# Reordering the preparation of a delta-rule recurrence: angles to GpSimd, values before queries, gate biases through PSUM

**Profile.** One profiled execution on the slowest core, in us unless ns is written; L12 is line 12 of the kernel. 1 busy time (PEld: TensorE's weight loads), 2 busy tenths in 40 slices (PEclk: granted clock), 3 DMA queues, 4 the chain that ended last, 5 costly groups with the idle time before them and its releaser, 6 DMA issues.

```text
span 623.8 us, 14542 instructions
## 1 busy us (share of the span) xinstructions
PE 570.7 (91%) x4722; PEld 490.6 (79%) x4722; DVE 458.6 (74%) x1367; ACT 427.5 (69%) x1033; POOL 369.8 (59%) x395
## 2 busy tenths in 40 slices
PE   6999999999999999989999799999965988799996
PEld 6788999689995899949999557977744756577885
DVE  8654568855678557776310889899999999998946
ACT  4275568556675467735677479899988898896433
POOL 5553056700576015743546412686999999998974
PEclk9699999999999999979999999887978998899989
DMA  8965652146421663125331200000000000000002
GB/s 271 312 245 88 169 106 62 52 50 177 75 65 49 89 154 70 52 53 75 74 60 43 75 0 1 2 2 2 0 1 2 0 2 1 1 2 2 2 3 68
DMA packets 104123, 39.86 MB, mean 64 GB/s; under 512 B 85906, under 2 KB 96178, under 8 KB 103922
## 3 DMA queue, kind: packets, MB, share of 16 engines
q1 hardware_dynamic: 98018, 29.34, 21.3%
q0 software_dynamic: 4480, 9.30, 4.4%
q10 hardware_dynamic: 1552, 0.30, 0.2%
HBM read 20.32 MB, written 18.59 MB: 62 GB/s over the span
## 4 chain that ended last, share of the span: by engine, by line
PE 52%; POOL 19%; DVE 13%; ACT 8%; issue 4%; DMA 3%; POOLq 0%; DVEq 0%; ACTq 0%; SPq 0%
PE PS L2396 18%; PE PS L2381 17%; POOL W1s L894 8%; POOL two_planes L812 5%; DVE W2s L1434 3%; POOL wide L816 2%; ACT W1s L1994 2%; PE PS L2296 2%; DMA wraw<-in_L_attn_Wo_dram 2%; PE PS L2763 1%; PE PS L2335 1%; POOL two_planes L815 1%; PE PS L2780 1%; PE PS L2325 1%; PE PS L2648 1%
## 5 line engine op out<-in xcount | busy, mean ns | idle before, releaser
L776 POOL DMA_INDIRECT sorted_x<-xrow,pos x93 | 90.4, 972 | 128.1 <-DVE pos L1249 70.6
L2396 PE MATMUL PS<-W2s,wide 128*128 x992 | 139.4, 284 | 0.0
L2381 PE MATMUL PS<-wide,swt 128*128 128x128 f32 x992 | 131.8, 276 | 1.2 <-DVE wide L1314 1.1
L2396 PEld LDWEIGHTS PS<-W2s,wide 128*128 128x128 f32 x992 | 126.7, 191 | 0.5
L2381 PEld LDWEIGHTS PS<-wide,swt 128*128 128x128 f32 x992 | 121.0, 192 | 2.0 <-DVE swt L1308 1.3
L1774 ACT ACTIVATE wide<-PS 128x512 f32<-128x512 f32 x124 | 73.2, 590 | 41.9 <-PE PS L2381 40.6
L1782 ACT ACTIVATE xrow<-PS,tags 128x144 f32<-128x144 f32 (+1 forms) x124 | 46.9, 378 | 41.8 <-PE PS L2396 40.0
L1994 ACT ACTIVATE W1s<-W1s,ab 128x128 f32<-128x128 f32 x168 | 51.3, 397 | 5.5 <-DVE W1s L1581 5.2
L1317 DVE STREAM_TRANSPOSE wide<-wide 128x128 f32<-128x128 f32 x116 | 33.4, 301 | 29.3 <-DMA wide<-sorted_x 28.4
L894 POOL TENSOR_TENSOR W1s<-W1s,kT 128x1024 f32<-128x1024 f32 x21 | 50.0, 2386 | 8.2 <-DVE W1s L1581 7.0
L781 POOL DMA_INDIRECT results<-xrow,pos x31 | 31.0, 1002 | 36.5 <-ACT xrow L1782 24.9
(11 more groups left out here) (434 smaller groups left out, 1330.1 us busy)
## 6 DMA issues: line engine op xcount, KB each, us to landing
wide<-sorted_x SPq DMA_DIRECT2D x224, 32.0 KB
sorted_x<-wide SPq DMA_DIRECT2D x9, 520.0 KB, 3.5
W1s<-in_L_ffn_W_dram SPq DMA_DIRECT2D x1, 4096.0 KB, 20.8
sorted_x<-wide SPq DMA_DIRECT2D x1, 2015.0 KB, 12.2
sorted_x<-xrow,pos POOLq DMA_INDIRECT x109, 2.5
sorted_x<-wide SPq DMA_DIRECT2D x3, 455.0 KB, 3.7
xres<-in_L_attn_x_dram SPq DMA_DIRECT2D x4, 256.0 KB, 4.8
xrow<-results SPq DMA_DIRECT2D x4, 256.0 KB, 4.1
```

Of the source, the lines that this page charges most:

```text
L776: pool.indirect_dma_start(xs_dram[l + 1][:, :], bass.IndirectOffsetOnAxis(ap=pos[:, t:t + 1], axis=0), xrow[:, t % NR, 0:XW], None).then_i ...
L2381: m = pe.matmul(PS[:, 2 + n, f * P:(f + 1) * P], w1st[:, (c - 1) % WB, f * P:(f + 1) * P], xring[:, (c - 1) % R, :], start=True, stop=True)
L2396: m = pe.matmul(PS[:, 4 + n, 0:w], hTs[:, n, f * P:(f + 1) * P], W2s[:, f * YW:f * YW + (E - 1) * NF + w][:, bass.ds(w2, w)], start=(f == ...
```

**Timings so far.**

| what | before |
|---|---|
| median of 3 runs | 622.03 us (622.0 to 624.67) |
| profiled execution, own time | 625.56 us |
| span of the profile | 623.8 us |
| busy: PE, DVE, ACT, POOL | 570.7, 458.6, 427.5, 369.8 us |
| first conv of VectorE starts | 360.27 us |
| sine and cosine done by ScalarE | 376.62 us |
| sixth and last conv ends | 390.60 us |
| first instruction of turn 0 on VectorE | 400.00 us |
| the same of turn 1 | 403.90 us |
| the same of turn 2 | 408.74 us |

**Task.**

```
ctrl = hidden @ W_ctrl + b_ctrl          # ug, ang, cand, q, k, v, a, be, og
q, k, v = heads(dwconv_silu(.))          # 4 taps, 16 heads of 8
q, k = q / |q|, k / |k|
cos_a, sin_a = cos(ang_in), sin(ang_in)
alpha, beta = sigmoid(a_in), sigmoid(be_in)
step: rot = rotation of the 2x2-mixed vector by ang;  vec = u * rot + (1-u) * cand
      delta = v - S.k ;  S = alpha * S + beta * k (x) delta ;  read = S.q
out = (concat[rms(reads), rms(vec)] @ W_out + b_out) * sigmoid(og_in)
# afterwards: top-1 router over 8 experts (logits = x @ router_w.T), added to the stream
```

**Modification.** GpSimd takes over from other engines: the first two steps of the angles' reduction (from VectorE), the four cosine parts and the two sine parts of the maps (from ScalarE), and the squares of the queries. Its sum of the key lengths is cut in halves around part of this. ScalarE reads the angles' bank before it loads the silu table, takes the root of the key lengths before the sixth silu and the tanh, and evacuates queries inside the turns. Values are the second of the three convolutions, queries the third. The gates' bias is put into PSUM by a matmul, the gate matmuls run in four short groups, and the tanh reads PSUM directly in four pieces, in place of VectorE's addition. The logits of the second router and the first candidate plane are computed ahead of the query chunks. The diff, cut:

```diff
     SUMS_AT = {SCALED_AT[2 * n + 1] + 1: n for n in range(NT)}
     SELT_AT = 6
     QUERY_EPS_AT = 4
-    SQUARES_OF_Q = 2
     VEC_AT = 8
     VSTEPS = C - 13
     VPER = 4
 
-    JOBS = (("angles0", 7), ("angles1", 0), ("k0", 1), ("k1", 7), ("k2", 0), ("k3", 1), ("q0", 7), ("v0", 1), ("q1", 0), ("q2", 6),
-            ("q3", 1), ("cand00", 4), ("cand01", 5), ("v1", 6), ("cand10", 4), ("cand11", 5), ("v2", 6), ("u00", 4), ("u01", 5),
+    JOBS = (("angles0", 7), ("angles1", 0), ("k0", 1), ("k1", 7), ("k2", 0), ("k3", 1), ("v0", 7), ("v1", 0), ("cand00", 4), ("cand01", 5),
+            ("q0", 6), ("q1", 0), ("q2", 4), ("q3", 5), ("cand10", 4), ("cand11", 5), ("v2", 6), ("u00", 4), ("u01", 5),
             ("v3", 6), ("u10", 4), ("u11", 5))
     JOB_BANKS = [bank for name, bank in JOBS]
     JOB_EV = {name: n + 1 for n, (name, bank) in enumerate(JOBS)}
...
                 step(pool.tensor_tensor(ysum[:, :, 0:n], yprod[:, :, 0, 0:n], yprod[:, :, 1, 0:n], ALU.add))
                 return pool.tensor_tensor(y0[:, :, stride // 2::stride], ysum[:, :, 0:n], z, ALU.add)
 
-            def squared_lengths():
-                pool.wait_ge(sq_ready, NG)
-                sq = key_squares.rearrange("p (m i) -> p m i", i=HD)
+            def squared_lengths(g0, g1):
+                pool.wait_ge(sq_ready, g1)
+                m = slice(g0 * SB * HP, g1 * SB * HP)
+                sq = key_squares.rearrange("p (m i) -> p m i", i=HD)[:, m, :]
                 step(pool.tensor_tensor(sq[:, :, 0:4], sq[:, :, 0:4], sq[:, :, 4:8], ALU.add))
                 step(pool.tensor_tensor(sq[:, :, 0:2], sq[:, :, 0:2], sq[:, :, 2:4], ALU.add))
-                pool.tensor_tensor(nstd, sq[:, :, 0], sq[:, :, 1], ALU.add).then_inc(len_ready, 1)
+                return pool.tensor_tensor(nstd[:, m], sq[:, :, 0], sq[:, :, 1], ALU.add)
+
+            def squared_queries(b):
+
+                half = slice(b * S, (b + 1) * S)
+                pool.wait_ge(post_ready, 2 * B + 1 + b)
+                pool.tensor_tensor(query_squares[:, half], post[2][:, half], post[2][:, half], ALU.mult).then_inc(sq_ready, 1)
+
+            def cosine(n):
+
+                return pool.tensor_scalar(cos_part[n], cosp, n2wblk[:, n:n + 1], wblk[:, n:n + 1], ALU.mult, ALU.add)
+
+            def sine(i):
+
+                return pool.tensor_scalar(mpl[:, 0, i, :], sinp, nwblk[:, 2 * i + 1:2 * i + 2], None, ALU.mult)
 
             def plane_summed(i):
 
-                pool.wait_ge(sincos, 4)
-                pool.wait_ge(cos_ready, 4 + i)
                 step(pool.tensor_tensor(mpl[:, 0, i, :], mpl[:, 0, i, :], cos_part[2 * i], ALU.add))
 
+            pool.wait_ge(pa_ev, 2)
+            step(pool.tensor_scalar(kp, angp, 1.0 / TWO_PI, ROUND, ALU.mult, ALU.add))
+            pool.tensor_scalar(kp, kp, ROUND, None, ALU.subtract).then_inc(ang_red, 1)
             pool.wait_ge(sincos, 2)
-            pool.tensor_tensor(cosp, cosp, cosp, ALU.mult).then_inc(cos_ready, 1)
-            squared_lengths()
+            step(pool.tensor_tensor(cosp, cosp, cosp, ALU.mult))
+            cosine(1).then_inc(cos_ready, 1)
+            cosine(3).then_inc(cos_ready, 1)
+            squared_lengths(0, 2)
+            sine(0)
+            sine(1)
+            cosine(0)
+            step(cosine(2))
+            plane_summed(0)
+            squared_lengths(2, NG).then_inc(len_ready, 1)
             pool.wait_ge(ab_ready, 1)
             pool.tensor_scalar(ab[:, :, :], ab[:, :, :], 0.5, 0.5, ALU.mult, ALU.add).then_inc(ab_ready, 1)
             pool.wait_ge(ab_ready, 2)
             pool.wait_ge(unit_ready, 1)
             binv = abraw[:, :, 0:HP]
-            step(pool.tensor_tensor(binv, ab[:, :, HP:2 * HP], nstd.rearrange("p (t h) -> p t h", t=C), ALU.mult))
             for tt in (slice(0, KB), slice(KB, C)):
+                step(pool.tensor_tensor(binv[:, tt, :], ab[:, tt, HP:2 * HP], nstd.rearrange("p (t h) -> p t h", t=C)[:, tt, :],
+                                        ALU.mult))
                 pool.tensor_tensor(bKc[:, tt, :, :], Kc[:, tt, :, :],
                                    binv[:, tt, :].unsqueeze(3).to_broadcast([P, tt.stop - tt.start, HP, HD]),
                                    ALU.mult).then_inc(bk_ready, 1)
             pool.tensor_tensor(Kc[:, KB:C, :, :], Kc[:, KB:C, :, :],
                                nstd.rearrange("p (t h) -> p t h", t=C)[:, KB:C, :].unsqueeze(3).to_broadcast([P, C - KB, HP, HD]),
                                ALU.mult).then_inc(bk_ready, 1)
-            plane_summed(0)
 
             def plane_scaled(r, i):
 
...
                 pool.wait_ge(planes_ready, r + 1)
 
...
                                        ALU.mult).then_inc(r_ready, 1)
                 if t < VEC_AT:
-                    if t == 2:
+                    if t == 1:
+                        squared_queries(1)
+                    elif t == 2:
                         plane_summed(1)
                     elif t == 4:
                         plane_scaled(0, 0)
...
                 n, b = k // B, k % B
                 o = post[n].rearrange("p (b t) -> p b t", b=B)[:, b, :]
                 dve.wait_ge(conv_in_ready, HALF * (k + 1))
-                step(dve.tensor_tensor(o[:, 0:K - 1], o[:, 0:K - 1], edge[:, n, 0:K - 1], ALU.subtract))
+                if k > 2:
+                    for a in range(K - 1):
+                        e = dve.tensor_scalar(o[:, a:a + 1], o[:, a:a + 1], edge[:, n, a:a + 1], None, ALU.subtract)
+                    step(e)
+                else:
+                    step(dve.tensor_tensor(o[:, 0:K - 1], o[:, 0:K - 1], edge[:, n, 0:K - 1], ALU.subtract))
                 for j in range(K - 2, -1, -1):
                     a = K - 1 - j
...
                 conv(k)
                 if k == 1:
-                    dve.wait_ge(pa_ev, 2)
-                    step(dve.tensor_scalar(kp, angp, 1.0 / TWO_PI, ROUND, ALU.mult, ALU.add))
-                    step(dve.tensor_scalar(kp, kp, ROUND, None, ALU.subtract))
+                    dve.wait_ge(ang_red, 1)
                     step(dve.scalar_tensor_tensor(out=angp, in0=kp, scalar=-TWO_PI_HI, in1=angp, op0=ALU.mult, op1=ALU.add))
                     step(dve.scalar_tensor_tensor(out=angp, in0=kp, scalar=-TWO_PI_LO, in1=angp, op0=ALU.mult, op1=ALU.add))
                     dve.tensor_scalar(angp, angp, PI_DOWN, -PI_DOWN, ALU.min, ALU.max).then_inc(ang_red, 1)
             turn_plane(1)
-            dve.wait_ge(pd_mm, 4)
-            for q in range(HS):
-                for k in range(2):
-                    half = part_rows(k)
-                    o = dve.tensor_tensor(abraw[part_rows(q), k * C // 2:(k + 1) * C // 2, :].rearrange("p t (n h) -> p t n h", n=2),
-                                          PS[half, 6, :].rearrange("p (t n q h) -> p q t n h", n=2, q=HS, h=HP)[:, q, :, :, :],
-                                          abbias[half, q, :].rearrange("p (n h) -> p n h", n=2).unsqueeze(1)
-                                          .to_broadcast([DP, C // 2, 2, HP]), ALU.add)
-            o.then_inc(pd_ev, 1)
+            turn_plane(3)
             dve.wait_ge(conv_done, 3 * B)
 
             def key_scales():
...
                                               nstd[:, t * HP:(t + KB) * HP].unsqueeze(2).to_broadcast([P, KB * HP, HD]), ALU.mult))
 
-            turn_plane(3)
             key_scales()
-            dve.wait_ge(pa_ev, JOB_EV["q0"])
+            dve.wait_ge(pa_ev, JOB_EV["v0"])
             loaded = next_keys(0)
             dve.wait_ge(consts1, 4)
...
             tokens_T(1, 2)
             tokens_T(1, 3)
             conv_input(0, 2)
-            preload(ACT.Silu)
             conv_input(0, 3)
             plane(angp, ACT.Identity, pbias[:, 4:5])
+            preload(ACT.Silu)
             conv_input(1, 0)
             conv_input(1, 1)
             silu(0)
             silu(1)
             conv_input(1, 2)
             conv_input(1, 3)
-            chunked(0, Kc, 0)
-            act.wait_ge(ang_red, 1)
+            act.wait_ge(ang_red, 2)
             act.activation(cosp, angp, ACT.Sin, scale=0.5).then_inc(sincos, 1)
             act.activation(sinp, angp, ACT.Sin).then_inc(sincos, 1)
+            chunked(0, Kc, 0)
+            silu(2)
             chunked(0, Kc, 1)
-            act.wait_ge(sincos, 2)
-            for i in range(2):
-                act.activation(mpl[:, 0, i, :], sinp, ACT.Copy, scale=nwblk[:, 2 * i + 1:2 * i + 2]).then_inc(sincos, 1)
             conv_input(2, 0)
             conv_input(2, 1)
-            silu(2)
             chunked(0, Kc, 2)
             conv_input(2, 2)
             conv_input(2, 3)
             silu(3)
             chunked(0, Kc, 3)
-            act.wait_ge(cos_ready, 1)
-            for n in (1, 3):
-                w = slice(n, n + 1)
-                act.activation(cos_part[n], cosp, ACT.Identity, bias=wblk[:, w], scale=n2wblk[:, w]).then_inc(cos_ready, 1)
             silu(4)
+            key_lengths()
+            value(0)
             silu(5)
```

(115 more changed lines are left out.)

**Effect.** The edit cost 0.65% of the run time.

| | before | after |
|---|---|---|
| median | 622.66 us (620.72 to 625.69, 12 runs) | 626.93 us (624.95 to 628.84, 12 runs) |
| ratio to before | | 1.0065, 95% interval 1.0046 to 1.0084 |
| span of the profile | 623.8 us | 626.4 us |
| busy: PE, DVE, ACT, POOL | 570.7, 458.6, 427.5, 369.8 us | 571.6, 456.9, 421.2, 388.6 us |

The change costs 4.3 us. VectorE and ScalarE have less to do, GpSimd 19 us more.

What follows compares the result with a forecast made beforehand. VectorE's convolutions, then a chain over all engines, with GpSimd becoming the longest path: lengths 397.5, root 399.3, silu and tanh 403.4, first turn 405.4 against 400.00, 5.4 us later; predicted 627.4 us, range 622.5 to 630.5.

Steps and rivals of the forecast that it cites:

- VectorE has no gaps in the turns, so a later first turn is a later end: VectorE from the first turn (400.00 us): runs without a gap, so a shift of this start shifts the end.
- The angles' first two steps cost 2.0 us each on GpSimd, and sine and cosine are done about one microsecond earlier: Ahead of the first turn: 2.0 us for 1024 columns, steps end near 370 us, sine and cosine near 375.5.
- GpSimd becomes the longest path, and the key lengths are complete some 37.2 us after the first convolution: Ahead of the first turn: about 22 us of GpSimd work after sine and cosine, lengths near 397.5 us, before at 392.55.
- Six scaled planes: GpSimd, between the cosine's square and the plane sum: 12.2 us for all six.
- The strongest way to the other side: GpSimd's scaled planes about 1 us, not 2: lengths near 391, first turn near 398, time 620; faster by over 0.5%: 0.11.
- The root waits for the lengths and then loads its table, 1.28 us: ScalarE ahead of the first turn: table 1.28 and root 0.5 follow the lengths, ending at 399.3 us.
- 5.4 us were forecast for the first turn: End of the chain ahead of the turns: first turn at 405.4 us against 400.00, 5.4 us later.
- The scaling of the gates, put at 1.04: GpSimd after the tanh (403.4 us): 1.04 us, then first scaled keys, 0.9, giving 405.4.
- the tanh 1.53 in place of 1.3: ScalarE behind the root and the sixth silu: tanh in four pieces, 1.3 us, done at 403.4.
- The last convolution ends some 1.6 us earlier: VectorE ahead of the first turn: about 1.4 us angle steps and 1.7 us gate biases leave; end near 389 us.
- Turn 3 may lose some tenths: In the turns: ScalarE is lighter, but VectorE had no gaps to win back; turn 3 may lose some tenths.

**Why the prediction was right in its direction and size, and where it was wrong.**

**Main cause.** The time before the first turn of the recurrence is set by a chain through GpSimd, and three of the instructions that the change moved there are of a slow form. They made the key lengths complete 37.00 us after the first convolution, where they had been at 32.28. GpSimd's tensor_scalar on 128x1024 floats took 1.04 to 1.20 us as a multiplication and an addition, but 2.78 with one subtraction, 2.84 with one multiplication, and 3.65 with a subtraction and an addition. With those three written as multiply-add, and nothing else changed, the lengths were complete at 32.95 and the first turn came at 39.62 us after the first convolution. It was 43.68 in the changed kernel and 39.73 in the kernel before. The ratio to before fell from 1.0065 to 0.9985 (0.9957 to 1.0013): the loss was gone.

The slow form stood in the trace of the kernel before, far from the stretch in question: one maximum with a constant, with integers as input, took 2.78 us on as many elements. The row, from the list of GpSimd's groups of instructions, gives busy time in us, mean time of one in ns, and idle time before it:

```profile
L730 POOL TENSOR_SCALAR dist<-wide 128x1024 f32<-128x1024 int32 x1 | 2.8, 2784 | 0.1
```

**Second cause, the order on ScalarE.** The change takes the root of the key lengths ahead of the sixth silu and the tanh. ScalarE then stood still 7.96 us for the lengths, and for the last 6.9 of them the silu's input lay ready. It loaded the silu table (1.28), did silu (1.06) and tanh (1.53) only afterwards, and VectorE waited 3.78 us more. With the root put back behind the tanh alone, the first turn came 2.89 us earlier and the ratio was 1.0035 (0.9999 to 1.0070). With both repairs the first turn came at 37.42 and the ratio was 0.9959 (0.9934 to 0.9984), so the rest of the change is worth a small gain. The two causes overlap: alone the repairs win 4.06 and 2.89 us at the first turn, together 6.26 and not 6.95.

Step by step:

- *VectorE has no gaps in the turns, so a later first turn is a later end.* Right: 3.95 us later at the first turn, 4.1 us later behind the last one, 4.3 us in the medians. The order of the work inside the turns changed too, and this cost nothing over all of them (164.0 and 164.2 us).
- *The angles' first two steps cost 2.0 us each on GpSimd, and sine and cosine are done about one microsecond earlier.* The time was right: 15.27 us after the first convolution, against 16.35 before. Both prices were wrong and cancelled: 1.04 and 2.78 us.
- *GpSimd becomes the longest path, and the key lengths are complete some 37.2 us after the first convolution (397.5 in the old trace's time).* Right: 37.00. But the terms under it were wrong both ways. Six scaled planes were put at 2.0 us each, from a row of 1.04 us for 512 columns. The four cosine planes took 1.19, the two sine planes 2.84. The row was itself no clean price: the same instruction took 0.62 us in the changed kernel, where VectorE's two-input instruction no longer ran beside it. An error of price and an error of form nearly cancelled (12.2 us forecast, 10.4 measured), and 1.8 us of hold-up by VectorE, which was not foreseen, filled the rest. That the sum met 37.0 so closely is luck.
- *The strongest way to the other side: scaled planes of 1 us instead of 2, and 620 us.* That price was true of four planes out of six. With all of them and the angle step at that price the kernel took 622.9 us beside 623.55 us of the kernel before, a ratio of 0.9985 whose interval holds 1: level, not clearly faster. The lengths came at 32.95 us after the first convolution, where this way had some 31.
- *The root waits for the lengths and then loads its table, 1.28 us.* Wrong: the table was loaded at 385.46, 9 us before the root could start at 394.70. Here the load did not wait for what the root waited for. This is most of the excess: 5.4 us were forecast for the first turn, 3.95 came. The scaling of the gates, put at 1.04, took 0.62, and the tanh 1.53 in place of 1.3. The silu's table behind the root did cost its 1.28.
- *The last convolution ends some 1.6 us earlier.* Wrong: 0.14 us (30.19 after the first one starts, against 30.33). VectorE gave two angle steps of 1.4 us together to GpSimd and waited 1.88 for them. A wait of 0.92 us ahead of the second convolution went away, and 0.4 us were lost again in the last four. This cost nothing further, as in the changed kernel the lengths came after the last convolution and set the first turn.
- *Turn 3 may lose some tenths.* Not in the changed kernel: VectorE did not wait there. It did wait 1.0 us where the root stood behind the tanh and ScalarE loaded one more table in turn 1. It waited 1.65 where the root stood ahead and only zeros were added to the three instructions, with the angle step at 3.65 us, and 1.80 with both. So late query chunks of TensorE and an additional table each use up ScalarE's slack there.

The hold-up between the engines agrees with the Trainium skill, "SBUF — State Buffer", section "Who interferes with whom": a VectorE instruction with two inputs in SBUF contends with a GpSimd instruction that reads SBUF, one with at most one SBUF input and outside the 2-port perf modes does not. Here VectorE's three-tap steps, with one input in PSUM, took 3.92 us for three whether GpSimd worked or not. Its second turned plane, with both inputs in SBUF, took 3.26 us beside GpSimd and 1.28 when moved away, and GpSimd's plane sum fell from 3.31 to 2.37. The times fit two engines that take turns: VectorE's first plane ran undisturbed (1.27) from 387.77 to 389.04 and GpSimd's sum, begun at 387.94, was late by 0.94. VectorE's second plane, begun at 389.08, ended 1.09 us after that sum, and GpSimd's next instruction was late by 0.87.

The Trainium skill, "GPSIMD Engine Reference", section "Engine selection", has one-input work on GpSimd at "roughly line-rate". The trace comes near that for multiply-add only: 1.04 us for 1024 columns, where VectorE took 0.68 for the same step in the kernel before. The other forms took 2.7 to 3.5 times as long as GpSimd's multiply-add.

**What to carry to other kernels.**

Work given to an idle engine is free only as long as that engine does not become the one that ends last. Price it with rows of the same operation, operand form and size, and check that nothing ran beside those rows. Look for such rows in the whole trace: the slow form was there once, 350 us ahead of the stretch. On GpSimd, write a scaling or a shift as a multiplication and an addition, and look at the row. Do not let an engine take an instruction whose input is late ahead of work whose input is ready: it cost 2.9 us here, where the silu table (1.28 us), the silu and the tanh all came behind the late root.

**What was not expected of the hardware.**

- GpSimd's tensor_scalar on 128x1024 floats: multiply-add 1.04 us with two constants and 1.19 with two per-partition operands; one multiplication 2.84; one subtraction 2.78; subtraction and addition 3.65. Adding 0.0 made one instruction 2.6 times faster (2.84 to 1.1) and another slower (2.78 to 3.65). Why the pairs differ so is not shown; other pairs were not tried.
- A table load of ScalarE ran 9 us ahead of the instruction that it belongs to, while that one waited.
- VectorE and GpSimd each lost time where they met for some 4 us: VectorE 2.0 us and GpSimd 1.8 us.
- The last stretch, behind the turns, took between 58.1 and 61.4 us in the eight profiles, with the same work in it; differences of that size between the spans of two profiles say nothing about a change.
